# The last batch's three remaining pairs of heads run overlapped, with VectorE scaling the weights

**Trace summary.** One profiled execution on the slowest core, in us unless ns is written; L12 is line 12 of the kernel. 1 busy time (PEld: TensorE's weight loads), 2 busy tenths in 40 slices (PEclk: granted clock), 3 DMA queues, 4 the chain that ended last, 5 costly groups with the idle time before them and its releaser, 6 DMA issues.

```text
span 3843.2 us, 62123 instructions
## 1 busy us (share of the span) xinstructions
PE 3157.8 (82%) x20621; PEld 1893.7 (49%) x20621; DVE 2647.2 (69%) x12885; ACT 1371.2 (36%) x3570; POOL 2736.8 (71%) x2852
## 2 busy tenths in 40 slices
PE   7378888888888888888888888888888887888787
PEld 4134445454545545454554545455454544545543
DVE  4666767786776778687776867767786876768322
ACT  2123243333424333343433334333333433333423
POOL 0177777777777777777777777777777777777772
PEclk7678999999998999999998999989898999999788
DMA  3023323232322323232332323233232323323320
GB/s 87 13 59 94 83 82 96 62 111 59 107 72 82 96 63 109 60 107 72 91 88 66 106 60 112 67 86 93 66 106 60 111 69 87 85 65 106 99 62 17
DMA packets 139976, 309.20 MB, mean 80 GB/s; under 512 B 54700, under 2 KB 56748, under 8 KB 139270
## 3 DMA queue, kind: packets, MB, share of 16 engines
q0 software_dynamic: 91136, 186.83, 18.6%
q1 hardware_dynamic: 48518, 118.40, 10.1%
HBM read 304.04 MB, written 0.99 MB: 79 GB/s over the span
## 4 chain that ended last, share of the span: by engine, by line
POOL 58%; issue 19%; DVE 10%; PE 10%; ACT 3%; DMA 0%; SPq 0%; POOLq 0%; DVEq 0%; ACTq 0%
POOL rowbuf L1214 58%; PE psum L438 2%; DVE lw L645 1%; DVE kvn L651 1%; PE psum L1545 1%; PE psum L1242 1%; DVE cr L908 1%; DVE lw L851 1%; DVE i L847 1%; DVE qT L1281 1%; DVE i L861 0%; DVE kT L1281 0%; PE psum L1173 0%; DVE bv L903 0%; PE psum L490 0%
## 5 line engine op out<-in xcount | busy, mean ns | idle before, releaser
L1214 POOL DMA_INDIRECT rowbuf<-table,idxT x2848 | 2736.6, 961 | 1037.5 <-issue 867.0
L438 PE MATMUL psum<-half_sb 128*128 128x484 f16 x2494 | 686.0, 397 | 32.1 <-ACT pr L1044 25.0
L438 PEld LDWEIGHTS psum<-half_sb 128*128 128x128 f16 x2494 | 230.2, 103 | 325.8 <-issue 136.9
L1535 PE MATMUL psum<-ranks,half_sb 128*128 128x512 f16 x512 | 207.5, 405 | 214.7 <-DVE kT L1281 111.1
L1281 DVE SCALAR_TENSOR_TENSOR qT<-psum,actT 128x512 f32<-128x512 f32 x256 | 174.9, 683 | 206.9 <-ACT actT L1056 206.6
L1545 PE MATMUL psum<-qT,ring 128*128 128x242 f32 x1024 | 270.8, 389 | 0.0
L1545 PE MATMUL psum<-kT,ring 128*128 128x242 f32 x1024 | 259.5, 376 | 0.0
L1535 PEld LDWEIGHTS psum<-ranks,half_sb 128*128 128x128 f16 x512 | 50.7, 99 | 396.8 <-DVE qT L1281 215.4
L1056 ACT ACTIVATE sm<-psum 128x512 f32<-128x512 f32 x256 | 153.7, 600 | 259.2 <-PE psum L1531 259.2
L1056 ACT ACTIVATE actT<-psum 128x512 f32<-128x512 f32 x256 | 152.8, 597 | 230.2 <-PE psum L1531 230.0
L1530 PE MATMUL psum<-score_hi,half_sb 128*128 128x512 f16 x512 | 206.2, 403 | 31.1 <-ACT actT L1056 29.8
(11 more groups left out here) (393 smaller groups left out, 6433.6 us busy)
## 6 DMA issues: line engine op xcount, KB each, us to landing
ring<-blocks SPq DMA_DIRECT2D x256, 384.0 KB
rowbuf<-table,idxT POOLq DMA_INDIRECT x2848
xwin<-x SPq DMA_DIRECT2D x32, 272.2 KB
xT_sb<-xT SPq DMA_DIRECT2D x32, 62.5 KB
const_sb<-const SPq DMA_DIRECT2D x1, 1227.0 KB
half_sb<-half SPq DMA_DIRECT2D x1, 1182.0 KB, 21.5
rowbuf<-lattice SPq DMA_DIRECT2D x1, 1024.0 KB, 13.9
out<-h SPq DMA_DIRECT2D x16, 60.5 KB
```

The lines of the kernel that those rows point to most:

```text
L438: nc.tensor.matmul(ps[bank][:, 0:DENSE * T], half_of("sel"), half_of("sel", 0, DENSE * T), start=True, stop=True)
L1214: pool.indirect_dma_start(rowbuf[:, n % SLOTS, i], None, table, bass.IndirectOffsetOnAxis(ap=idxT[b % 2][:, at:at + 1], axis=0))\
L1535: nc.tensor.matmul(ps[5][:, 0:COLS], half_of("sel", 128 * j), ranks[:], start=True, stop=True)\
```

**Timings so far.**

| what | us |
|---|---|
| median of 3 runs | 3844.54 (3841.64 to 3847.23) |
| the profiled execution's own time | 3844.97 |
| its span | 3843.2 |
| busy: PE / DVE / ACT / POOL | 3157.8 / 2647.2 / 1371.2 / 2736.8 |
| mean granted TensorE clock | 0.906 of full speed |
| POOL's gathers (L1214), share of the chain that ended last | 58% |

**Computes.**

```python
kv_scores, indices = _pk(x, Wq_pk, pk_keys)
ind = indices + offsets[None, None, :, None]
k = jnp.einsum('bnhk,bnhkd->bnhd', kv_scores, keys_table[ind])
v = jnp.einsum('bnhk,bnhkd->bnhd', kv_scores, values_table[ind])
sim = jnp.einsum('bihd,bjhd->bhij', q, k)
sim = jnp.where(causal, sim, neg)
attn = jax.nn.softmax(sim, axis=-1)
out = jnp.einsum('bhij,bjhd->bhid', attn, v)
return out.transpose(0, 2, 1, 3).reshape(b, n, HEADS * DIM) @ Wo
```

**Modification.** In the last turn of the attention, only the first pair in order (heads pair 3) keeps the old loop. The other three (n = 1, 2, 3) go through new functions. Pair n = 2 has buffers of its own (`pr2`, `prT2`, `qp2`, `nmax3`, `rsum3`, `rinv3`, in a gather slot and constants that are no longer needed) and uses other PSUM banks (4, 6, 7) than pairs n = 1 and 3 (0 to 3). The order of each engine's work interleaves the pairs. VectorE, not ScalarE, multiplies the weights by the reciprocal sums. `late_tensor`'s fillers of 484 columns around these pairs are replaced by `idle_tensor`'s of 384 columns. Ahead of the rows of the last full unit there are 28 fillers in place of 18.

```diff
@@ -31,6 +31,7 @@
 PLACES = 21
 SLOT_COUNT = 18
 PAIRS = (3, 0, 1, 2)
+LAST = {1: (0, 1, 2, 3), 2: (4, 7, 6, 7), 3: (0, 1, 2, 3)}
 LATE = {1: 6, 2: 1, 4: 6, 6: 3, 7: 1, 9: 8, 11: 1, 14: 16, 15: 1, 16: 3}
 MAIN = (STEPS - HELD) * GROUP
 QUAD = 12 * H2
@@ -238,6 +239,10 @@
         b_stat, b_mv = (spare[:, a:a + 2 * n].rearrange("p (t n) -> p t n", t=2) for a, n in ((8, 6), (20, 2)))
         b_std, b_rstd = spare[:, 24:26], spare[:, 26:28]
         b_g64 = spare[:, 28:28 + 2 * H3].rearrange("p (t h) -> p t h", t=2)
+        late = rowbuf[:, 2].rearrange("p i c -> p (i c)")
+        pr2 = late[0:P, 0:4 * T].rearrange("p (i t) -> p i t", i=2)
+        prT2, qp2 = late[0:P, 4 * T:4 * T + 6 * P].rearrange("p (i t) -> p i t", i=2), late[:, 7 * T:8 * T]
+        nmax3, rsum3, rinv3 = (spare[:, a:a + 4].rearrange("p (i t) -> p i t", i=2) for a in (48, 52, 56))
         psum = ctx.enter_context(nc.psum_tensor("psum", [128, 8, 512], fp32))
         ps = [psum[:, i] for i in range(8)]
 
@@ -1234,7 +1239,7 @@
                     m = 32 * -(-size(u - 1) // 4)
                     last = nc.tensor.transpose(ps[7][:, 128:128 + m], dense[0:m], K("ident", m)[:, 0:m])
                 if u < UNITS:
-                    late_tensor(pe, seen, 18 if u < UNITS - 1 else 3)
+                    late_tensor(pe, seen, (18, 28, 3)[max(0, u - UNITS + 3)])
                     pe.wait_ge(fetched[(b * UNITS + u) % SLOTS], landed(b * UNITS + u))
                     for a in range(4):
                         for i in range(a, size(u), 4):
@@ -1289,8 +1294,10 @@
 
         def mixed_vector(dve, seen, b):
 
-            while seen.items < 40:
+            while seen.items < (10 if seen.late else 40):
                 item_vector(dve, seen)
+            if seen.heads and seen.late:
+                last_vector(dve, seen)
             if seen.dense:
                 dve.wait_ge(s_d_zc, seen(s_d_zc))
                 own = lambda a: a.rearrange("p (h i) -> p h i", h=DENSE)
@@ -1441,8 +1448,76 @@
                                            accum_out=cnt[:, 2 + t:3 + t]).then_inc(s_dve, seen.one())
             dve.wait_ge(s_dve, seen.steps)
 
+        def last_scalar(act, seen):
+            copied_pair(act, seen, 1)
+            copied_pair(act, seen, 2)
+            raised_pair(act, seen, 1)
+            raised_pair(act, seen, 2)
+            carried_pair(act, seen, 1)
+            joined_pair(act, seen, 1)
+            copied_pair(act, seen, 3)
+            carried_pair(act, seen, 2)
+            joined_pair(act, seen, 2)
+            raised_pair(act, seen, 3)
+            carried_pair(act, seen, 3)
+            joined_pair(act, seen, 3)
+
+        def copied_pair(act, seen, n):
+            even, odd, query = entry(n)
+            act.wait_ge(s_m_prep, seen(s_m_prep))
+            for i, values in enumerate((even, odd)):
+                nc.scalar.activation(vh[:, n % 2, :, C * i:C * i + C], values[0:P].rearrange("p (t c) -> p t c", t=2), ACT.Copy)
+            queries = qp2 if n == 2 else qp[:, 0:T]
+            nc.scalar.activation(queries, query, ACT.Copy, scale=C ** -0.5).then_inc(s_m_copied, 1)
+
+        def raised_pair(act, seen, n):
+            weights, most, sums = (pr2, nmax3, rsum3) if n == 2 else (pr, nmax2, rsum2)
+            act.wait_ge(s_m_max, seen(s_m_max))
+            for i in range(2):
+                for t in range(2):
+                    m = P if t == 0 else T
+                    last = nc.scalar.activation(weights[:, i, t * T:t * T + m], ps[LAST[n][2 + i]][0:P, t * T:t * T + m], ACT.Exp,
+                                                bias=most[:, i, t:t + 1], accum_out=sums[:, i, t:t + 1])
+            last.then_inc(s_m_exp, 1)
+
+        def carried_pair(act, seen, n):
+            weights = prT2 if n == 2 else prT
+            act.wait_ge(s_m_pT, seen(s_m_pT))
+            for i in range(2):
+                last = nc.scalar.activation(weights[:, i, 0:3 * P], ps[turned_bank(n, i)][0:P, 0:3 * P], ACT.Copy)
+            last.then_inc(s_m_pTc, 1)
+
+        def joined_pair(act, seen, n):
+            act.wait_ge(s_m_oT, seen(s_m_oT))
+            nc.scalar.activation(outT[:, PAIRS[n]], sum_bank(n)[:, 0:T], ACT.Copy).then_inc(s_m_oTc, 1)
+
+        def last_vector(dve, seen):
+            most_pair(dve, seen, 1)
+            most_pair(dve, seen, 2)
+            scaled_pair(dve, seen, 1)
+            scaled_pair(dve, seen, 2)
+            most_pair(dve, seen, 3)
+            scaled_pair(dve, seen, 3)
+
+        def most_pair(dve, seen, n):
+            most, banks = (nmax3, psum[0:P, 6:8]) if n == 2 else (nmax2, psum[0:P, 2:4])
+            dve.wait_ge(s_m_sim, seen(s_m_sim))
+            nc.vector.tensor_reduce(most[:, :, 0], banks[:, :, 0:P], AX.X, ALU.max, negate=True)
+            nc.vector.tensor_reduce(most[:, :, 1], banks[:, :, T:2 * T], AX.X, ALU.max, negate=True).then_inc(s_m_max, 1)
+
+        def scaled_pair(dve, seen, n):
+            weights, sums, inverse = (pr2, rsum3, rinv3) if n == 2 else (pr, rsum2, rinv2)
+            dve.wait_ge(s_m_exp, seen(s_m_exp))
+            nc.vector.reciprocal(inverse[:], sums[:]).then_inc(s_dve, seen.one())
+            dve.wait_ge(s_dve, seen.steps)
+            for i in range(2):
+                for t in range(2):
+                    row = weights[:, i, t * T:t * T + (t + 1) * P]
+                    last = nc.vector.tensor_scalar(row, row, inverse[:, i, t:t + 1], None, ALU.mult)
+            last.then_inc(s_m_norm, 1)
+
         def heads_scalar(act, seen, b):
-            for n, p in enumerate(PAIRS):
+            for n, p in enumerate(PAIRS[:1] if seen.late else PAIRS):
                 if seen.heads:
                     act.wait_ge(s_m_prep, seen(s_m_prep))
                     for i in range(2):
@@ -1477,6 +1552,8 @@
                     act.wait_ge(s_m_oT, seen(s_m_oT))
                     nc.scalar.activation(outT[:, p], ps[2][:, 0:T], ACT.Copy).then_inc(s_m_oTc, 1)
                 keep_sums(act, seen, seen.pair())
+            if seen.heads and seen.late:
+                last_scalar(act, seen)
             if seen.dense:
                 act.wait_ge(s_d_z, seen(s_d_z))
                 nc.scalar.activation(expd[0][:], ps[4][:, 0:COLS], ACT.Copy).then_inc(s_d_zc, 1)
@@ -1603,8 +1680,6 @@
                     last.then_inc(s_m_sim, 1)
                 dense_tensor(pe, seen, b + 1, range(8 * n + 2, 8 * n + 6))
                 if seen.heads:
-                    if n and seen.late:
-                        joined_tensor(n - 1)
                     late_tensor(pe, seen, 13)
                     pe.wait_ge(s_m_norm, seen(s_m_norm))
                     for i in range(2):
@@ -1624,11 +1699,103 @@
                     last.then_inc(s_m_oT, 1)
                 sum_rows(pe, seen, seen.pair())
             dense_end_tensor(pe, seen, b + 1)
-            if seen.heads:
+            if seen.heads and seen.late:
+                last_tensor(pe, seen, b)
+            elif seen.heads:
                 pe.wait_ge(s_m_oTc, seen(s_m_oTc))
-                for n in range(3 if seen.late else 0, 4):
+                for n in range(4):
                     last = joined_tensor(n)
                 last.then_inc(s_m_out, 1)
+
+        def last_tensor(pe, seen, b):
+
+            pe.wait_ge(s_kept, (b + 1) * STEPS)
+            turned_pair(b, 1)
+            turned_pair(b, 2)
+            scored_pair(pe, seen, b, 1)
+            scored_pair(pe, seen, b, 2)
+            pe.wait_ge(s_m_oTc, seen(s_m_oTc))
+            joined_tensor(0)
+            idle_tensor(12)
+            weighed_pair(pe, seen, 1)
+            idle_tensor(4)
+            summed_pair(pe, seen, 1)
+            turned_pair(b, 3)
+            pe.wait_ge(s_m_oTc, seen(s_m_oTc))
+            joined_tensor(1)
+            scored_pair(pe, seen, b, 3)
+            weighed_pair(pe, seen, 2)
+            idle_tensor(4)
+            summed_pair(pe, seen, 2)
+            idle_tensor(3)
+            pe.wait_ge(s_m_oTc, seen(s_m_oTc))
+            joined_tensor(2)
+            idle_tensor(8)
+            weighed_pair(pe, seen, 3)
+            idle_tensor(3)
+            summed_pair(pe, seen, 3)
+            idle_tensor(1)
+            pe.wait_ge(s_m_oTc, seen(s_m_oTc))
+            joined_tensor(3).then_inc(s_m_out, 1)
+
+        def idle_tensor(n):
+
+            for _ in range(n):
+                nc.tensor.matmul(ps[5][:, 128:512], half_of("sel"), half_of("sel", 0, 384), start=False, stop=True,
+                                 skip_group_check=True)
+
+        def entry(n):
+
+            even, odd = LAST[n][0:2]
+            return ps[even][:, 0:128], ps[odd][:, 0:128], ps[odd][:, T:2 * T]
+
+        def turned_pair(b, n):
+            own, p, low, high = kvT[b % 2], PAIRS[n], slice(0, C), slice(C, 2 * C)
+            even, odd, query = entry(n)
+            for t in range(2):
+                nc.tensor.transpose(even[0:P, t * C:t * C + C], own[high, 2 * p, tile(t)], const_sb[high, high])
```

(42 more changed lines are left out.)

**After the run.** Change in run time: -0.26%.

The changed kernel took 3836.73 us in the median of 9 runs (3832.41 to 3840.2); the kernel before, on the same chips, 3844.79 us (3841.64 to 3850.68, 9 runs). The ratio is 0.9974 with a 95% interval of 0.9965 to 0.9982: faster by 10.0 us (6.9 to 13.5 us) by the ratio, and by 8.1 us by the two medians.

The account below looks back on a forecast made before the run. Gathers and pipeline turns bound the kernel up to 3779 us; the change acts on the tail. 33.3 - 10.0 + 2.9 - 0.6 = 25.6 us saves at least 7.7, likeliest near 10 with the clock: 3834.8 us, range 3831 to 3839.5.

Parts of the forecast that it names:

- What the stage saves comes off the end one for one.: Behind the last rows: everything later waits for the bare pairs' projection, so savings on their 33.3 us shorten the end equally.
- One pair, 10.0 us, leaves the chain.: Bare pairs: with two sets of banks the second runs in gaps of the first and third, removing 10.0 us.
- The second pair's transposes delay the first pair's scores, about 0.9 us.: Interleaved bare pairs: the second's transposes queue before the first's scores, giving back about 0.9 us, an estimate.
- The second pair's copies and product delay the third's exponentials, about 2 us.: Interleaved bare pairs: the second's copies and product queue before the third's exponentials, giving back about 2 us, an estimate.
- VectorE scales in some 1.2 us instead of ScalarE's 1.46 us, 0.3 us saved in each of two pairs.: Weight scaling: moving from ScalarE's 1.46 us to VectorE's some 1.2 us saves 0.3 us in each pair on the chain.
- Together 25.6 us with the slow start kept.: Bare pairs with last projection: 25.6 us instead of 33.3, TensorE's clock still 0.50 as the first pair starts.
- Ten more fillers fill the 1.91 us in which TensorE waited for the last full unit's rows, and if the clock then holds, about 2 us come back; 60%.: Before the last full unit's rows: fillers close TensorE's 1.91 us gap; a held clock, 60%, saves about 2 us more.
- The rival: Tail: late fillers, low clock through both interleaved pairs and back layers, third pair waiting; overlap lost, 3847 us.
- the clock's 2 us: Last rows, transposes and scores: about 2 us less if the granted clock holds after the ten added fillers, 60%.

**Why the prediction was right, and which of its terms were not.**

The prediction was 3834.8 us, 9.7 us saved, within 3831 to 3839.5 us; measured were 3836.73 us, and 10.0 us saved by the ratio of runs on the same chips.

The main cause of the measured outcome is the overlap. In the kernel before, the three pairs of heads that need the last gathered rows (the bare pairs) ran one after the other behind these rows, and took 33.3 us with the last projection (the stage), each step waiting for the one before it on another engine. The changed kernel's stage took 22.0 us, and from the start of GpSimd's last gather to the end it saved 10.3 us. With the pairs put back in series, and VectorE's scaling, the new buffers and the 28 fillers (matmuls whose results nobody reads) ahead of the last full unit's rows kept, the stage took 31.0 us and the ratio to the kernel before was 0.9993 (0.9983 to 1.0002) instead of 0.9974. With those 28 fillers back at 18, and so at about the same low clock as before, the overlapped stage took 23.9 us: overlap and VectorE's scaling save 9.4 us of it.

The overlap alone is worth 7 to 8 us. In series, at the higher clock, the second pair cost 9.55 us and the third, with the last projection, 10.67 us. Overlapped, the second's 9.55 us are gone and the third takes 12.37 us, which gives 1.70 us back: 7.85 us are left. The first pair gains nothing by the overlap: it took 9.62 us in the changed kernel, and a pair in series at the same clock 9.55 us. The other 1.2 us between 31.0 and 22.0 us lie in the first pair, which took 10.81 us in series at a fallen clock. The two stages that both had a low clock at their start, 31.0 and 23.9 us, differ by 7.2 us.

The steps of the prediction, one by one:

- *What the stage saves comes off the end one for one.* Held. The stage is 11.3 us shorter, the start of the stage 0.4 us later after the last gather and the layers behind it 0.6 us longer, which makes 10.3 us.
- *One pair, 10.0 us, leaves the chain.* Held: the chain of the changed kernel has the first pair, then the third, and with the faster scaling the pair that left would have cost 9.55 us.
- *The second pair's transposes delay the first pair's scores, about 0.9 us.* Mis-sized: it measured nothing. The first pair's scores began 1.69 us after its first transpose in the changed kernel, and 1.69 us after it in the middle pair of the kernel before, too (first rows below). ScalarE's copies of the first pair, which the scores wait for anyway, take as long as the second pair's transposes. In the old order fillers stood there.
- *The second pair's copies and product delay the third's exponentials, about 2 us.* Near: the third pair's maxima were ready at 3795.08 us, its exponentials began at 3796.83 us, 1.75 us later, behind two copies of the second pair. In series they began 0.02 us after the maxima.
- *VectorE scales in some 1.2 us instead of ScalarE's 1.46 us, 0.3 us saved in each of two pairs.* Mis-sized: VectorE took 1.00 us, and a pair in series costs 9.55 us where it had cost 10.02 us, 0.47 us less. The forecast added up whole durations, 0.40 us for each operation of 242 columns and half of it for each of 121. Measured were 0.34 and 0.28 us, and their sum, 1.24 us, is the forecast's 1.2 us by two errors that offset each other. But the four operations took 1.00 us from the first one's start to the last one's end, as each begins before the record of the one before it ends. The row that gave the 0.40 us shows the same: the next operation began 0.33 us after it (3816.68 us, second rows below). And the move does more than its own difference: with ScalarE scaling in the overlapped order the stage took 2.6 us more than one with VectorE's scaling that entered at the same clock. ScalarE is the engine that both pairs need: the second pair's exponentials (1.69 us), the two scalings (1.33 and 1.35 us) and the first pair's weight copy stood one behind the other on it.
- *Together 25.6 us with the slow start kept.* With the measured terms: 33.3 - 10.0 + 1.75 - 2 x 0.47 = 24.1 us; the overlapped stage with a slow start measured 23.9 us, and that kernel saved 8.1 us by its ratio of 0.9979 (0.9969 to 0.9988).
- *Ten more fillers fill the 1.91 us in which TensorE waited for the last full unit's rows, and if the clock then holds, about 2 us come back; 60%.* This is the step that failed in part. The fillers did fill the gap: before the last full unit's rows TensorE had no idle time. The stage at the higher clock was 1.9 us shorter, so the size held. But of four profiled executions with 28 fillers only one, the changed kernel's, kept the clock at 1.00 through the first bare pair; in the other three it fell to 0.50 in it. And in that one the fillers began at the lower clock, took 6.5 us instead of 5.7 us and ran 1.4 us past the last gather's start. Put into the kernel before alone they gave a ratio of 0.9997 (0.9988 to 1.0007): no measurable part of the outcome.
- *The rival: the fillers end after the rows have landed, the clock stays low, the third pair waits, and the overlap is lost.* The fillers did end late, and the third pair did wait, 1.75 us; neither cost the overlap, and the stage entered at the low clock still saved 9.4 us.

So the mechanism of the overlap was right, and that the total came within 0.3 us of the forecast is in part luck. The terms of the overlap and the scaling were too pessimistic, by 0.9, 0.25 and 0.3 us, 1.5 us together, and the clock's 2 us, which the forecast counted in full, were given a chance that the executions seen don't bear out. These errors offset each other.

Timeline of the kernel before, the middle pair's first transpose and its scores: start, length, engine, line, operation, count, idle time before.

```profile
3791.48 0.31 PE L1582 MATMUL psum<-const_sb,kvT 64*121 64x64 f32 x1
...
3793.17 0.89 PE L1597 MATMUL psum<-kvT,qp 64*121 64x121 f32 x8
```

The same, the operation that followed the one priced at 0.40 us, which began at 3816.35 us:

```profile
3816.68 0.39 DVE L1354 TENSOR_SCALAR cr<-psum 64x242 f32<-64x242 f32 x1
```

Operations of the changed kernel by form, VectorE, within the stage: line, engine, operation, shapes, count, busy us, mean ns, idle us before.

```profile
L1516 DVE TENSOR_SCALAR pr<-pr,rinv 121x242 f32<-121x242 f32 x4 | 1.4, 339 | 0.0
...
L1516 DVE TENSOR_SCALAR pr<-pr,rinv 121x121 f32<-121x121 f32 x4 | 1.1, 281 | 0.1
```

Another 121 columns cost 339 - 281 = 58 ns, 0.48 ns each. The Trainium skill, on the page "VectorE: DVE Perf Modes", section "Mode 2×_2P — use both read ports for one tensor", says that an fp32 tensor_scalar from SBUF to SBUF gets two results a cycle, and that PSUM, with one read port, does not allow it. With the clock of 0.96 GHz that the page's Specifications give, two results a cycle would be 0.52 ns a column, an estimate from that page; the 0.48 ns measured here agree with it. The row that read PSUM was longer, 0.40 against 0.34 us for 242 columns, but it had 64 partitions and not 121, and no run here changes the source memory alone.

**What to carry to other kernels.**

Where small chains of dependent steps run in series at the end of a kernel, a second set of buffers and banks can let one of them vanish into the gaps of its neighbours, as here; what is given back is read off the engine that both need, here ScalarE. Moving a step off that engine can then be worth more than the difference of its two durations (2.6 us against twice 0.46 us here). Price a group of operations from the distance between starts, and not from the sum of durations. Fillers for the clock should be judged by several executions and not by one trace, and cost time themselves when they outlast the wait (1.4 us behind the start of the last gather here).

**What the runs showed that was not expected.**

The granted clock after the same 28 fillers differed from execution to execution of nearly the same tail: it stayed at 1.00 in one and fell some 4 to 7 us after the fillers' end, by the windows, in three. In these three TensorE's longest pause between the fillers' end and the fall was 0.8 us, and the clock had stood at 1.00 when the fillers began. In the one that kept it the clock had just fallen (0.52 from 3770 to 3772 us) and came back during the fillers. Whether that made the difference is not shown, as no run tried it. The Trainium skill, on the page "TensorE: Matmul & The Clock Gate", Part 1, says that how many matmuls run at the lower clock after a start varies from run to run of the same kernel. The statement is about the rise; the four executions here differ in the same way in the fall.

And the start of the last gather lay between 3769.71 and 3784.09 us in six profiled executions of kernels whose work before it is the same but for ten fillers: 14.4 us, more than the whole effect of the change. Part of it is there from the beginning. Waits of GpSimd in the kernel before, and then in the run with ScalarE's scaling: engine, tile, line, what it waited for, us in total, times, longest.

```profile
POOL rowbuf L1214 <- DVE idxT L791: 167.7, 1, 167.7
```

```profile
POOL rowbuf L1219 <- DVE idxT L796: 174.4, 1, 174.4
```

GpSimd waits once for the first batch's indices, 167.7 us in the one and 174.4 us in the other, and its gathers then run nearly without a pause, so these 6.7 us are part of the 10.5 us between the two last gathers. The totals of one kernel spread over 8 to 19 us. That this comes from the same place is likely but not shown, since each kernel has one profiled execution. Effects of 1 to 2 us in the tail are lost in such a spread, and were read from the traces, from the last gather on.
